# Norm and feed-forward of a transformer layer as one pipeline over pairs of chunks

## The diff under test

The all-engine stops within and between layers are taken out, and each engine waits for the data it needs. The norm of the first two chunks is put into the last steps of the attention pipeline. The norm of every later pair is put into the feed-forward of the pair ahead of it. The variance is summed by a matmul with a 128x128 matrix of ones, so that it stands on all partitions, and the inverse root is Ln and Exp over 128x512 on ScalarE; the per-column sums, the reciprocal, the diagonal and the spreading matmul go. The norm's shift is folded into the biases by six narrow matmuls a layer, and its scale into the VectorE multiply. Gelu output and the two product banks have two slots each instead of three, and the third tile is padded from 85 to 128 rows. ScalarE loads the tables of Gelu and of Ln/Exp once each a pair. SyncE queues the feed-forward weights at the third step of the attention pipeline, and the next layer's inputs after the last attention output.

The diff, cut to its core:

```diff
...
+FF_PAD = FF_TILES * P
+FF_SLOTS = 2
 QK_SCALE = 8.0
 SCALE_A = 8.0 ** -0.5
...
+        bias6 = sb("bias6", [P, 2 * FF_TILES])
+        n_sq = sq
+        n_r = t2
+        gelu = qT[:, :, :].rearrange("p (i a) n -> p i (a n)", i=FF_SLOTS)
         hid = (t1[:, :, :], room)
 
...
+        var_banks = sc
+        gate_banks = (sc[0], tr[0])
+        linear_banks = (sc[1], tr[1])
 
         bar = sem("bar")
         passed = sem("passed")
 
...
-        attn_over = sem("attn_over")
-        norm_over = sem("norm_over")
-        ffn_over = sem("ffn_over")
+        stage_over = sem("stage_over")
...
-            def step_b(base, s, par, front, mid, back, tail, since):
+            def step_b(n, more, s, par, front, mid, back, tail, since):
+                base = NBLK * n
                 g = base + s
+                if since == 2:
+
+                    if more:
+                        sp.wait_ge(w_split, 2 * PARTS * n + 2 * PARTS)
+                        sp.sem_inc(passed, 1)
+                        load_w(n + 1)
+                    sp.wait_ge(f_done, NCHUNK * n + 2)
+                    sp.sem_inc(passed, 1)
+                    load_ffn(n)
...
             with sp.Fori(0, LAYERS - 1) as n:
-
-                sp.wait_ge(w_split, 2 * PARTS * n + 2 * PARTS)
-                load_w(n + 1)
-                pipeline_b(sp, lambda *a: step_b(NBLK * n, *a))
-
-                sp.wait_ge(attn_over, 4 * n + 4)
+                pipeline_b(sp, lambda *a: step_b(n, True, *a))
+
+                sp.wait_ge(y_ready, NBLK * n + NBLK)
                 load_attn(n + 1)
-
-                sp.wait_ge(ffn_over, 3 * n + 6)
-                load_ffn(n + 1)
             sp.wait_ge(w_split, 2 * PARTS * LAYERS)
-            pipeline_b(sp, lambda *a: step_b(NBLK * (LAYERS - 1), *a))
+            pipeline_b(sp, lambda *a: step_b(LAYERS - 1, False, *a))
...
                 pipeline_b(pool, lambda *a: step_b(NBLK * L, *a))
-                over(pool, attn_over)
-                over(pool, norm_over)
-
-                pool.wait_ge(attn_over, 4 * L + 4)
+
+                pool.wait_ge(v_ready, 2 * NBLK * L + 2 * NBLK)
                 pool.wait_ge(in_w, 16 * L + 32)
                 split_weights(L + 1)
                 scale_tables(L + 1)
                 split_x(L + 1, f_done, NCHUNK * L + 3)
...
+                if since == NBLK:
+                    norm_squared(base // (NBLK // NCHUNK), 0)
+                    norm_squared(base // (NBLK // NCHUNK) + 1, 1)
+                if since == NBLK + 1:
+
+                    act.wait_ge(added, 4 * base + 4 * NBLK)
+                    norm_root(base // (NBLK // NCHUNK), 0)
+                    norm_root(base // (NBLK // NCHUNK) + 1, 1)
+
+            def norm_squared(n, h):
+
+                act.wait_ge(n_centered, n + 1)
+                act.activation(n_sq[:, h, :], n_banks[h][:, :], ACT.Square).then_inc(n_squared, 1)
+
+            def norm_root(n, h):
+
+                act.wait_ge(n_done, n + 1)
+                act.wait_ge(n_var, n + 1)
+                act.activation(n_r[:, h, :], var_banks[h][:, :], ACT.Ln, bias=eps_col[:, 0:1],
+                               scale=1.0 / E).then_inc(n_logged, 1)
+                act.wait_ge(n_logged, n + 1)
+                act.activation(n_r[:, h, :], n_r[:, h, :], ACT.Exp, scale=-0.5).then_inc(n_rooted, 1)
+
+            def feed_forward(n, norm):
+
+                act.preload_act_table_set("gelu_and_others")
+                for h in range(2):
+                    for t in range(FF_TILES):
+                        u = FF_TILES * (n + h) + t
+                        i = (FF_TILES * h + t) % FF_SLOTS
+                        if norm and h == 1 and t == 2:
+                            norm_squared(n + 3, 1)
+
+                        act.wait_ge(hid_ready, u + 1)
+                        act.wait_ge(gate_ready, u + 1)
+                        act.activation(gelu[:, i, :], gate_banks[i][:, :], ACT.Gelu,
+                                       bias=bias6[:, t:t + 1]).then_inc(gelu_done, 1)
+                    if norm and h == 0:
+                        norm_squared(n + 2, 0)
+                act.sem_inc(passed, 1)
+                act.preload_act_table_set("natural_log_exp_and_others")
+                if norm:
+                    norm_root(n + 2, 0)
+                    norm_root(n + 3, 1)
 
...
             with act.Fori(0, LAYERS) as L:
-
-                act.wait_ge(ffn_over, 3 * L + 3)
+                pipeline_b(act, lambda *a: step_b(NBLK * L, *a))
+                with act.Fori(0, NCHUNK // 2 - 1) as k:
+                    act.sem_inc(passed, 1)
+                    feed_forward(NCHUNK * L + 2 * k, True)
                 act.sem_inc(passed, 1)
-                act.preload_act_table_set("natural_log_exp_and_others")
-                pipeline_b(act, lambda *a: step_b(NBLK * L, *a))
-                over(act, attn_over)
-                layer_norm(L + 3, L)
-                over(act, norm_over)
-                feed_forward(L)
-                over(act, ffn_over)
-            act.wait_ge(ffn_over, 3 * LAYERS + 3)
-            layer_norm(3 + LAYERS)
+                feed_forward(NCHUNK * L + NCHUNK - 2, False)
...
+                if since == NBLK:
+
+                    dve.wait_ge(bias_ready, base // NBLK + 1)
+                    dve.tensor_tensor(bias6[:, :], n_banks[1][:, 0:2 * FF_TILES], vec[:, 0:2 * FF_TILES],
+                                      ALU.add).then_inc(bias_done, 1)
...
+                if since == NBLK + 1:
+                    normalised(base // (NBLK // NCHUNK), 0, 0)
+                    normalised(base // (NBLK // NCHUNK) + 1, 1, 1)
+
+            def normalised(n, c, h):
+
+                dve.wait_ge(n_rooted, n + 1)
+                dve.scalar_tensor_tensor(N[:, bass.ds(chunk_col(c), CHUNK)], n_banks[h][:, :], vec[:, 7:8],
+                                         n_r[:, h, :], ALU.mult, ALU.mult).then_inc(n_done, 1)
+
+            def feed_forward(n, c, norm):
+                for h in range(2):
+                    for t in range(FF_TILES):
+                        u = FF_TILES * (n + h) + t
+                        i = (FF_TILES * h + t) % FF_SLOTS
+
+                        dve.wait_ge(linear_ready, u + 1)
+                        dve.wait_ge(gelu_done, u + 1 + FF_SLOTS)
+                        dve.scalar_tensor_tensor(hid[h][:, t, :], linear_banks[i][:, :],
+                                                 bias6[:, FF_TILES + t:FF_TILES + t + 1], gelu[:, i, :],
+                                                 ALU.add, ALU.mult).then_inc(hid_ready, 1)
+                if norm:
+                    normalised(n + 2, c + 2, 0)
+                    normalised(n + 3, c + 3, 1)
+                for h in range(2):
+                    at = chunk_col(c + h)
+
+                    dve.wait_ge(f_ready, n + h + 1)
+                    dve.scalar_tensor_tensor(Y[:, bass.ds(at, CHUNK)], po[h][:, :], vec[:, 6:7],
+                                             Y[:, bass.ds(at, CHUNK)], ALU.add, ALU.add).then_inc(f_done, 1)
 
             dve.memset(Y[:, :], 0.0).then_inc(zeroed, 1)
 
             dve.sem_inc(ln_rec, 2)
             dve.sem_inc(ln_scaled, TURN)
...
+                    if since == 2:
+                        pe.wait_ge(f_done, base // (NBLK // NCHUNK) + 2)
...
+                if since == NBLK:
+
+                    n = base // (NBLK // NCHUNK)
+                    pe.wait_ge(in_ffn, 48 * (base // NBLK) + 48)
+                    pe.wait_ge(v_copied_even, g)
+                    for t in range(2 * FF_TILES):
+                        last = pe.matmul(n_banks[1][:, t:t + 1], w1[:, (t + FF_TILES) % (2 * FF_TILES), :],
+                                         vec[:, 8:9], start=True, stop=True)
+                    last.then_inc(bias_ready, 1)
+                    pe.wait_ge(v_copied_odd, g)
+                    norm_centered(0, 0)
+                    pe.wait_ge(bias_done, base // NBLK + 1)
+                    norm_centered(1, 1)
...
+                if since == NBLK + 1:
+
+                    norm_variance(base // (NBLK // NCHUNK), 0)
+                    norm_variance(base // (NBLK // NCHUNK) + 1, 1)
...
+            def norm_centered(c, h):
+
+                at = chunk_col(c)
+                pe.matmul(n_banks[h][:, :], center_halves[:, 0:P], Y[:, bass.ds(at, CHUNK)], start=True, stop=False)
+                pe.matmul(n_banks[h][:, :], center_halves[:, P:2 * P], Y[:, bass.ds(at - 1, CHUNK)], start=False,
+                          stop=True).then_inc(n_centered, 1)
+
+            def norm_variance(n, h):
+
+                pe.wait_ge(n_squared, n + 1)
+                pe.matmul(var_banks[h][:, :], all_ones[:, :], n_sq[:, h, :], start=True, stop=True).then_inc(n_var, 1)
+
+            def feed_forward(n, c, norm):
+                for h in range(2):
+                    x = N[:, bass.ds(chunk_col(c + h), CHUNK)]
+                    for t in range(FF_TILES):
+                        u = FF_TILES * (n + h) + t
```

(185 more changed lines are left out.)

## The program it belongs to

```python
# x: (2, 2048, 128); first a windowed attention over 16 heads of 8 with a norm before and after,
# then six layers (16 heads of 64, window 32), then a norm and the outer residual
def ffn_layer(x, g, bln, W1, b1, W2, b2):
    mu = x.mean(-1, keepdims=True)
    var = ((x - mu) ** 2).mean(-1, keepdims=True)
    xn = (x - mu) / jnp.sqrt(var + 1e-05) * g + bln
    hg = xn @ W1 + b1                      # 128 -> 2 x 341
    a, gate = jnp.split(hg, 2, -1)
    return a * jax.nn.gelu(gate, approximate=False) @ W2 + b2
for i in range(6):
    x = attn_layer(shift_tokens(x), Wqkv[i], q_scale[i], k_scale[i], Wo[i]) + x
    x = ffn_layer(shift_tokens(x), ln_g[i], ln_b[i], W1[i], b1[i], W2[i], b2[i]) + x
```

## The kernel as it stood

| what | value |
| --- | --- |
| time, median of 3 runs | 4292.26 us (4285.04 to 4301.16) |
| profiled execution: time, span | 4278.1 us, 4276.3 us |
| PE busy (share of the span) | 3854.5 us (90%) |
| DVE, ACT, POOL busy | 2784.7 (65%), 2818.1 (66%), 2166.5 (51%) us |
| mean granted TensorE clock | 0.934 of full speed |

### Its profile

How to read it: one execution, slowest core, us unless ns; L and a number is a source line. 1 busy time by engine, 2 the same in 40 slices (tenths; PEclk the granted TensorE clock), 3 DMA queues, 4 the chain that set the end, 5 groups by cost and what they waited for, 6 DMA issues and landing times.

```text
span 4276.3 us, 184664 instructions
## 1 busy us (share of the span) xinstructions
PE 3854.5 (90%) x69664; PEld 2915.8 (68%) x69664; DVE 2784.7 (65%) x5516; ACT 2818.1 (66%) x10635; POOL 2166.5 (51%) x2032
## 2 busy tenths in 40 slices
PE   8999967999878999879998889998789998799988
PEld 5777735888537888447886368884478874588863
DVE  4444335888547888457886368884478874588853
ACT  4555525888437888247886268884378882588852
POOL 1000036677435776346776157773457753567720
PEclk8999978999889999889999889998899999899998
DMA  1000023455214555034553035551245540355520
GB/s 36 0 0 0 0 75 84 125 129 129 73 44 107 128 128 125 26 84 117 128 128 104 23 98 128 128 128 56 60 108 128 128 110 26 82 124 128 128 77 20
DMA packets 209997, 368.43 MB, mean 86 GB/s; under 512 B 23922, under 2 KB 83571, under 8 KB 207251
## 3 DMA queue, kind: packets, MB, share of 16 engines
q1 hardware_dynamic: 209812, 365.98, 33.3%
HBM read 235.74 MB, written 104.99 MB: 80 GB/s over the span
## 4 chain that ended last, share of the span: by engine, by line
PE 81%; issue 6%; DVE 4%; ACT 3%; DMA 2%; POOL 2%; SPq 1%; DVEq 0%; POOLq 0%; ACTq 0%
PE tr L1150 16%; PE po L1246 8%; PE pj L1131 7%; PE po L1223 7%; PE sc L1205 6%; PE pj L1133 6%; PE pj L1132 6%; PE po L1291 3%; PE sc L1064 3%; PE sc L1200 2%; PE tr L1047 2%; PE po L1102 1%; DMA xs_lo<-XL 1%; ACT t L565 1%; PE pj L1279 1%
## 5 line engine op out<-in xcount | busy, mean ns | idle before, releaser
L471 POOL TENSOR_TENSOR t<-t,rn 128x512 f32<-128x512 f32 x768 | 794.4, 1045 | 636.3 <-ACT rn L654 620.8
L464 POOL TENSOR_TENSOR t<-t 128x512 f32<-128x512 f32 x768 | 987.9, 1286 | 237.3 <-DVE t L865 236.7
L665 ACT ACTIVATE pr<-sc,nbias 128x64 f32<-128x64 f32 x3072 | 944.7, 342 | 168.4 <-DVE nbias L872 167.8
L665 ACT ACTIVATION_READ_ACCUMULATOR pr<-sc,nbias 128x1 f32 x3072 | 716.5, 233 | 0.0
L863 DVE TENSOR_TENSOR t<-pj,tab 128x512 f32<-128x512 f32 x768 | 526.9, 686 | 247.2 <-ACT sq L612 234.9
L1131 PE MATMUL pj<-w_hi,xs_hi 128*128 128x512 f32 x1152 | 571.0, 496 | 125.7 <-DMA xs_lo<-XL 97.3
L612 ACT ACTIVATE sq<-pj 128x512 f32<-128x512 f32 x768 | 483.2, 629 | 140.8 <-PE pj L1133 137.3
L847 DVE TENSOR_REDUCE ss<-sq 128x8 f32<-128x512 f32 x768 | 520.0, 678 | 45.0 <-ACT sq L612 44.8
L1132 PE MATMUL pj<-w_lo,xs_hi 128*128 128x512 f32 x1152 | 467.6, 406 | 7.2 <-issue 7.2
L1133 PE MATMUL pj<-w_hi,xs_lo 128*128 128x512 f32 x1152 | 469.6, 408 | 0.0
L1150 PE MATMUL tr<-ident,t 128*128 128x128 f32 x3072 | 452.7, 281 | 14.9 <-POOL t L471 13.4
(11 more groups left out here) (145 smaller groups left out, 6872.8 us busy)
## 6 DMA issues: line engine op xcount, KB each, us to landing
vW<-v_rows SPq DMA_DIRECT2D x384, 512.0 KB
v_rows<-vN SPq DMA_DIRECT2D x192, 512.0 KB, 2.6
tab<-in_tab SPq DMA_DIRECT2D x6, 2048.0 KB, 11.1
xs_hi<-N SPq DMA_DIRECT2D x384, 32.0 KB, 5.0
xs_lo<-XL SPq DMA_DIRECT2D x384, 32.0 KB, 4.6
X<-in_wqkv SPq DMA_DIRECT2D x6, 1536.0 KB, 7.4
wo<-in_wo SPq DMA_DIRECT2D x6, 512.0 KB, 3.7
X<-in_x SPq DMA_DIRECT2D x2, 1024.0 KB, 6.0
```

Source lines behind the costliest of these rows:

```text
L464: pool.tensor_tensor(t1[:, n, :], t1[:, n, :], t2[:, n % 2, :], ALU.add).then_inc(added, 1)
L471: pool.tensor_tensor(each, each, rn[:, n, :].unsqueeze(2).broadcast_to([P, 8, DH]), ALU.mult).then_inc(rotated, 1)
L665: last = act.activation(pr[:, p, a, :], sc[a][:, KEYS * p:KEYS * p + KEYS], ACT.Exp, bias=nbias[:, u:u + 1], accum_out=rsum[:, u:u + 1])
```

## Timing with the edit

Faster: a run takes 4.9% less time than it did.

The changed kernel takes 4080.0 us, median of 4 runs (4072.6 to 4094.2), against 4293.4 us before: a ratio of 0.951, 95% interval 0.948 to 0.954, or 213 us less.

What follows compares the result with a forecast made beforehand. TensorE was taken to set the pace only in part between layers: 85 us for 126.4 gains 41 in five layers, 31 in the last, about 235 us in sum, so 4057. Expected 4060 us, range 4010 to 4115.

Steps and rivals of the forecast that it cites:

- the attention's end: First pair's norm in the draining attention pipeline: estimated at 6 us a layer.
- the pace of a pair: Feed-forward: six f32 matmuls of 0.86 us add 5.2 us on TensorE; three pairs take 20.6 us, the last 15.5.
- the roots and the table loads: Feed-forward pairs: two table loads of 1.28 us each and the roots fit beside 5.2 us of second products.
- the seam of 12.4 us: Last stop to next layer's projection: the 12.4 us wait for inputs goes, since first blocks are staged early.
- the start of a layer: Start of the next layer, after the feed-forward: estimated at 2 us.
- to take one layer for all: Between layers: one stretch of 126.4 us, forecast at 85, gives a gain of 41 in each of five layers.
- The strongest way to slower: Between layers: short waits keep TensorE at half clock, 6 + 155 + 2 us a layer, about 4,510 us; slower 0.04.

## Afterwards

### Why the prediction was right, and which term was off

- The main cause of the 213 us is the norm. The old norm was a chain over four engines with TensorE idle a quarter of the time, 48.6 us in the layer whose rows were read. Two runs split the gain. With only the form of the norm changed (ones-matmul for the variance, Ln and Exp on all partitions) and every stop kept, the kernel took 4194 us instead of 4291: 97 us. With the pipelined norm and the stops put back it took 4113: a further 81 us, for the overlap with the attention's end and the feed-forward and for the rest of the change, such as feed-forward weights queued early; no run tells these apart. Without the stops it takes 4080: the last 33 us.
- The prediction said that TensorE would set the pace of a pair and that six more products of 0.86 us would make it 20.6 us. The trace of the changed kernel shows 20.60 us, with TensorE busy in 77.0 of 77.0 us at full clock.
- It said that the roots and the table loads would fit beside the second products. They do: with the variance moved behind those products, a wait of 2.2 us appeared in a pair and the feed-forwards grew by 56 us in all. On this ScalarE Ln and Exp follow one another without a table load between them; in the six layers the loads of 1283 ns stand only where Gelu comes or goes. The Trainium skill, page "ScalarE: Activation LUTs", section "Table sets: the hidden batching unit", says that one set, `natural_log_exp_and_others`, holds both; the trace agrees, with 48 loads for 24 pairs.
- It said that the seam of 12.4 us would go. The five seams sum to -0.9 us instead of 60.2.
- The first mis-sized term is the start of a layer, up to the projection of its seventh block, put at 2 us more. It is 5.9 us more (six starts, 640.7 against 605.3 us). In the old kernel the weights were queued while all engines waited at the seam or the seam's blocks were on their way; now they are queued among the first steps, whose blocks wait behind them: 9.69 us to land instead of 6.36. With the projection weights alone loaded elsewhere, the starts lost 22.8 of those 35.4 us, although the kernel did not become faster by that: 4083 us, with 6.8 us of longer pauses of TensorE where the load went. VectorE adds two pauses that the old stop hid, 2.78 and 1.38 us, without a releaser in the profile; with the stops put back the starts shrank by 8 us. The first stands where VectorE jumps back to the head of the layer loop, the second close behind it. The Trainium skill, page "Runtime: NRT & Kernel Launch", section "Instruction fetch mechanics", says that a taken branch to a page not at hand waits for a fetch. The trace agrees: in all five turns of the loop both pauses end 1.3 to 1.5 us after an 8 KB transfer of the kind "instruction" on queue q14 has ended. That this queue is VectorE's is inferred from this timing; no run changed the code's place to test it.
- The second is the attention's end, put at 6 us more. From the last projection to the last attention output the six layers took 179.4 us before and 194.4 after, 2.5 us more a layer, although 5.2 us of centering and variance products and the narrow bias products now stand there. The kernel before had a pause of TensorE in the head outputs, 2.9 to 5.4 us in each layer and with no releaser in the profile, and the sixteen output products behind it took 3.6 to 3.8 us in every layer. In the changed kernel the pause is 1.5 to 2.1 us in five layers and 4.0 in one; behind the pauses of 1.45 and 1.78 us the output products took 2.05 us, behind the others 3.5 to 3.8. So part of the added work stands where TensorE had waited.
- Over six layers the starts cost 25 us more than forecast (35.4 against 10) and the attention's end 16 less (20.4, counted to the first feed-forward product, against 36). These two errors pull in opposite ways. A third was to take one layer for all: the old norm took 48.6 us there and 47.3 on average, the old feed-forward with its seam 77.9 and 76.8, which made the old stages some 15 us too long in sum. That 4060 was only 20 us off rests in part on this luck.
- The strongest way to slower, half clock through the stage, priced at about 4510 us (its own terms sum to about 4520), did not come: in the feed-forward of the changed kernel TensorE has no gap and the granted clock is 1.00. Where a run put a wait of about 2 us into three pairs of a layer, it was still 0.96 to 1.00.

### What to carry to other kernels

As this kernel shows, a norm between two stages that are bound by TensorE can cost little more than its matmuls, if its other steps are placed beside products that do not depend on it; count the matmuls it adds, and check that its longest chain fits beside those products. An all-engine stop also hides things: the transfers queued in it, and an engine's pause at a loop's end. Before such a stop is taken out, list what is queued or waits there, because it comes back in the first steps of the next stage. Where an engine pauses without a releaser, look whether a transfer of its code ends just before it goes on: a weight load put beside it can lengthen such a pause.

### What the runs showed of the hardware that was not expected

TensorE pauses in the middle of the head outputs at the end of every layer's attention, without a releaser in the profile: 2.9 to 5.4 us before, 1.5 to 4.0 in the changed kernel. The output products behind it then ran at about half speed (3.5 to 3.8 us instead of 2.05), except in two layers of the changed kernel (pauses of 1.45 and 1.78 us; behind one of 1.69 they were slow too).

The trace shows what ends such pauses. Over the seven kernels TensorE paused 158 times for more than 1.2 us in the head outputs, at the start or the end of a layer, and each time it went on 1.1 to 1.6 us after a 16 KB transfer of the kind "instruction" on queue q8 had ended. In the third layer of the changed kernel that transfer ended at 2246.53 us and the products went on at 2247.87. The pause at the attention's end stands behind the same product in every layer. All this fits an engine that waits for its next stretch of code; that queue q8 is TensorE's is inferred from the timing.

A lower granted clock goes with a longer stretch ahead of the first layer: in the profiled executions the first projection came between 645 and 666 us, with a mean granted clock of 0.86 to 0.90 over the first 640 us (the latest at 0.86, the earliest at 0.90) and the code of the stretch unchanged. A difference of 10 us between two kernels is therefore read from the stage and not from the span.
